# A four-layer gated block on eight cores: when the expert weights' splits run, and in what order their weights are sent for

## What was changed

The order of the latent items is new on all four engines: ScalarE's splits and GpSimd's lows come later among the others, and TensorE takes pair 2's heads ahead of the first queries. Quads 0 to 3 are sent for between the query weights (quad 0 behind pair 3's, quad 1 behind pair 5's, quads 2 and 3 behind pair 7's), and the shared weights behind them. The tables that turn the keys have a transfer and a semaphore of their own. The mean of the absolute weights is one product by a constant matrix that holds the factor, and two columns that VectorE adds and bounds in one step. The lower bound of the greatest hidden entry is a constant column behind `hid`, taken in by the maximum, where a step of its own applied it. The rounding of `a_rnd` is a `tensor_scalar` with an immediate where a broadcast column was added. Three folds in place of one are copied ahead of the turned hidden entries. The arithmetic is otherwise the same.

```diff
+CONSTS_KEYS = CONSTS_EARLY + 2 * KT * DC
...
-PE_LATENT = (("heads", 0), ("heads", 1), ("spread", 0), ("queries", 0), ("queries", 1), ("rest_queries", 0),
-             ("rest_queries", 1), ("heads", 2), ("fold", 13), ("heads", 3), ("fold", 14), ("queries", 2),
-             ("rest_reduced", 0), ("queries", 3), ("reduced", 0), ("rest_queries", 2), ("rest_queries", 3), ("heads", 4),
-             ("reduced", 1), ("scores", 0), ("queries", 4), ("rest_reduced", 1), ("heads", 5), ("rest_queries", 4),
-             ("scores", 1), ("reduced", 2), ("fold", 15), ("rest_reduced", 2), ("heads", 6), ("scores", 2), ("turned", 0),
-             ("rest_reduced", 3), ("queries", 5), ("rest_queries", 5), ("reduced", 3), ("values", 0), ("scores", 3),
-             ("output", 0), ("turned", 1), ("rest_reduced", 4), ("queries", 6), ("heads", 7), ("rest_queries", 6),
-             ("reduced", 4), ("values", 1), ("reduced", 5), ("scores", 4), ("rest_reduced", 5), ("turned", 2),
-             ("queries", 7), ("rest_queries", 7), ("values", 2), ("reduced", 6), ("scores", 5), ("rest_reduced", 6),
-             ("output", 1), ("turned", 3), ("output", 2), ("rest_reduced", 7), ("reduced", 7), ("scores", 6), ("turned", 4),
-             ("scores", 7), ("values", 3), ("turned", 5), ("output", 3), ("values", 4), ("turned", 6), ("values", 5),
-             ("output", 4), ("turned", 7), ("output", 5), ("values", 6), ("values", 7), ("output", 6), ("output", 7))
-ACT_LATENT = (("heads", 0), ("heads", 1), ("split", 0), ("split", 1), ("heads", 2), ("fold", 13), ("split", 2), ("split", 3),
-              ("heads", 3), ("fold", 14), ("split", 4), ("reduced", 0), ("split", 5), ("heads", 4), ("split", 6),
-              ("split", 7), ("scores", 0), ("reduced", 1), ("heads", 5), ("split", 8), ("split", 9), ("scores", 1),
-              ("reduced", 2), ("fold", 15), ("heads", 6), ("scores", 2), ("reduced", 3), ("values", 0), ("scores", 3),
-              ("heads", 7), ("reduced", 4), ("values", 1), ("reduced", 5), ("scores", 4), ("values", 2), ("reduced", 6),
-              ("scores", 5), ("reduced", 7), ("scores", 6), ("values", 3), ("scores", 7), ("values", 4), ("values", 5),
-              ("values", 6), ("values", 7))
-POOL_LATENT = (("low", 0), ("queries", 0), ("low", 1), ("queries", 1), ("low", 2), ("low", 3), ("queries", 2), ("low", 4),
-               ("scaled", 0), ("queries", 3), ("low", 5), ("scaled", 1), ("queries", 4), ("low", 6), ("scaled", 2),
-               ("queries", 5), ("scaled", 3), ("low", 7), ("queries", 6), ("low", 8), ("low", 9), ("scaled", 4),
-               ("scaled", 5), ("scaled", 6), ("scaled", 7))
+PE_LATENT = (("heads", 0), ("heads", 1), ("spread", 0), ("heads", 2), ("queries", 0), ("queries", 1), ("rest_queries", 0),
+             ("rest_queries", 1), ("fold", 13), ("heads", 3), ("fold", 14), ("queries", 2), ("rest_queries", 2),
+             ("reduced", 0), ("rest_reduced", 0), ("heads", 4), ("queries", 3), ("rest_reduced", 1), ("scores", 0),
+             ("rest_queries", 3), ("reduced", 1), ("queries", 4), ("heads", 5), ("reduced", 2), ("scores", 1),
+             ("rest_queries", 4), ("rest_reduced", 2), ("heads", 6), ("reduced", 3), ("fold", 15), ("scores", 2),
+             ("rest_reduced", 3), ("turned", 0), ("queries", 5), ("rest_queries", 5), ("values", 0), ("reduced", 4),
+             ("scores", 3), ("rest_reduced", 4), ("turned", 1), ("queries", 6), ("rest_queries", 6), ("heads", 7),
+             ("scores", 4), ("rest_reduced", 5), ("turned", 2), ("queries", 7), ("rest_queries", 7), ("reduced", 5),
+             ("values", 1), ("scores", 5), ("output", 0), ("output", 1), ("turned", 3), ("rest_reduced", 6), ("reduced", 6),
+             ("reduced", 7), ("values", 2), ("scores", 6), ("rest_reduced", 7), ("turned", 4), ("scores", 7), ("values", 3),
+             ("turned", 5), ("output", 2), ("values", 4), ("output", 3), ("turned", 6), ("output", 4), ("values", 5),
+             ("turned", 7), ("output", 5), ("values", 6), ("values", 7), ("output", 6), ("output", 7))
+ACT_LATENT = (("heads", 0), ("heads", 1), ("heads", 2), ("fold", 13), ("heads", 3), ("fold", 14), ("reduced", 0),
+              ("heads", 4), ("reduced", 1), ("scores", 0), ("split", 0), ("heads", 5), ("split", 1), ("split", 2),
+              ("reduced", 2), ("scores", 1), ("heads", 6), ("split", 3), ("fold", 15), ("split", 4), ("reduced", 3),
+              ("scores", 2), ("split", 5), ("values", 0), ("split", 6), ("split", 7), ("reduced", 4), ("scores", 3),
+              ("split", 8), ("split", 9), ("heads", 7), ("scores", 4), ("reduced", 5), ("values", 1), ("scores", 5),
+              ("reduced", 6), ("values", 2), ("reduced", 7), ("scores", 6), ("values", 3), ("scores", 7), ("values", 4),
+              ("values", 5), ("values", 6), ("values", 7))
+POOL_LATENT = (("queries", 0), ("queries", 1), ("queries", 2), ("queries", 3), ("scaled", 0), ("low", 0), ("queries", 4),
+               ("scaled", 1), ("low", 1), ("low", 2), ("scaled", 2), ("queries", 5), ("low", 3), ("scaled", 3),
+               ("queries", 6), ("scaled", 4), ("low", 4), ("low", 5), ("scaled", 5), ("low", 6), ("scaled", 6), ("low", 7),
+               ("scaled", 7), ("low", 8), ("low", 9))
 DVE_LATENT = (("queries", 0), ("queries", 1), ("queries", 2), ("scores", 0), ("queries", 3), ("sums", 0), ("scores", 1),
               ("queries", 4), ("sums", 1), ("scores", 2), ("turned", 0), ("queries", 5), ("sums", 2), ("scores", 3),
-              ("turned", 1), ("sums", 3), ("queries", 6), ("scores", 4), ("turned", 2), ("queries", 7), ("sums", 4),
+              ("turned", 1), ("queries", 6), ("sums", 3), ("scores", 4), ("turned", 2), ("sums", 4), ("queries", 7),
               ("scores", 5), ("turned", 3), ("sums", 5), ("scores", 6), ("turned", 4), ("scores", 7), ("sums", 6),
               ("turned", 5), ("sums", 7), ("turned", 6), ("turned", 7))
 
 FIRST_REDUCED = {p: min(("rest_reduced", "reduced"), key=lambda stage: PE_LATENT.index((stage, p))) for p in range(HP)}
+
+QUADS_BEHIND = ((), (), (), (0,), (), (1,), (), (2, 3))
...
-        spread = sb("spread", [P, P])
+        unround = sb("unround", [P, 1])
+        spread, mean_of = sb("spread", [P, P]), sb("mean_of", [P, P])
...
-            pre, hid = rsb("pre", [P, 2, HALF]), rsb("hid", [P, 2, HALF])
+            pre, hid_room = rsb("pre", [P, 2, HALF]), rsb("hid", [P, HID + 1])
+            hid = hid_room[:, 0:HID].rearrange("p (n h) -> p n h", n=2)
...
+            sp.dma_start(c_sb[:, CONSTS_EARLY:CONSTS_KEYS], consts[:, CONSTS_EARLY:CONSTS_KEYS]).then_inc(ck_in, 16)
             for p in range(4, HP):
                 fold_weights(p)
-            sp.dma_start(c_sb[:, CONSTS_EARLY:], consts[:, CONSTS_EARLY:]).then_inc(c2_in, 16)
+            sp.dma_start(c_sb[:, CONSTS_KEYS:], consts[:, CONSTS_KEYS:]).then_inc(c2_in, 16)
             for p in range(HP):
                 sp.dma_start(query_raw[:, p * QRW:(p + 1) * QRW], query_w[p]).then_inc(query_in[p], 16)
+                for q in QUADS_BEHIND[p]:
+                    sp.dma_start(quad(q), experts[q]).then_inc(e_in[q], 16)
             sp.dma_start(sh_sb[:], shared).then_inc(sh_in, 16)
             raw = range(OWN_QUADS, OWN_QUADS + RAW_QUADS)
-            for q in range(QUADS):
+            for q in range(OWN_QUADS, QUADS):
...
+            nc.gpsimd.memset(mean_of[:], 2.0 / (D * HID)).then_inc(ones_ready, 1)
...
-            g.wait_ge(c2_in, 16)
+            g.wait_ge(ck_in, 16)
...
-            copy_folds("h1", slice(0, 1))
+            copy_folds("h1", slice(0, 3))
             for n in range(2):
                 act.wait_ge(hT_turned, 2 * n + 2)
                 nc.scalar.activation(hqT[:, n, D:2 * D], bank[TURNED_BANK[2 * n + 1]][:, 0:D], ACT.Copy, bias=-ROUND
                                      ).then_inc(hqT_act, 1)
-            copy_folds("h1", slice(1, None))
+            copy_folds("h1", slice(3, None))
...
                 if n == 0:
                     pe.wait_ge(negmax_ready, QH)
                 else:
                     pe.wait_ge(w_scale_ready, 1)
-                for i in range(2):
-                    at = 2 * n + i
-                    last = nc.tensor.matmul(bank[2][:, n:n + 1], ones[:], w_abs[:, at:at + 1], start=(i == 0), stop=(i == 1))
-                last.then_inc(w_sum_ready, 1)
+                parts = slice(2 * n, 2 * n + 2)
+                nc.tensor.matmul(bank[2][:, parts], mean_of[:], w_abs[:, parts], start=True, stop=True).then_inc(w_sum_ready, 1)
...
-                own(nc.vector.tensor_scalar(w_mean[:, n:n + 1], bank[2][:, n:n + 1], 2.0 / (D * HID), TINY, ALU.mult, ALU.max))
+                own(nc.vector.tensor_scalar(w_mean[:, n:n + 1], bank[2][:, 2 * n:2 * n + 1], bank[2][:, 2 * n + 1:2 * n + 2], TINY,
+                                            ALU.add, ALU.max))
...
-            dve.wait_ge(unround_ready, 2)
-            nc.vector.scalar_tensor_tensor(out=a_rnd[:], in0=xn[:], scalar=ascale[:], in1=rounding[:].broadcast_to([P, D]),
```

(21 more changed lines are left out.)

## The computation

```python
x = x + tanh(g_xattn[0]) * _L0_xattn_ref(_layernorm(x), ctx, ctx, ...)   # causal attention, 16 heads of 16
x = x + tanh(g_ffn[0]) * _L0_ffn_ref(_layernorm(x), w1, b1, w2, b2)      # ternary weights, 8-bit activations
x = x + tanh(g_xattn[1]) * _L1_xattn_ref(_layernorm(x), ctx, ...)        # latent attention, below
x = x + tanh(g_ffn[1]) * _L1_ffn_ref(_layernorm(x), ...)                 # router, 64 experts, top 8, and a shared one

# _L1_xattn_ref: 16 heads
q_hk = (hidden_q @ Wq.T).reshape(Bv, Sv, H, K)
q_big = apply_rope(einsum('bshk,hkq->bshq', q_hk, w_kc_q))
kv_r = apply_rope(kv_c)
q_r = einsum('bshq,hqr->bhsr', q_big, W_qr)
k_r = einsum('bld,hdr->bhlr', kv_r, W_kr)
attn = softmax(einsum('bhsr,bhlr->bhsl', q_r, k_r))
ctx_c = einsum('bhsl,bld->bhsd', attn, kv_r)
ctx = einsum('bhsd,hkd->bhsk', ctx_c, w_kc_kv) ...
return ctx @ Wo.T

# _L0_ffn_ref: act_quant scales by 127 / max(|x|), weight_quant by 1 / mean(|w|), both bounded below by 1e-5
```

## The kernel as it stood

| what | value |
|---|---|
| time, median of 3 runs (all: 134.41, 135.12, 145.64) | 135.12 us |
| the profiled execution's own time | 134.51 us |
| its span, slowest core (all: 130.8 to 132.7) | 132.7 us |
| PE, PEld busy | 117.7 us (89%), 86.1 us (65%) |
| DVE, ACT, POOL busy | 84.0, 77.5, 54.1 us (63, 58, 41%) |
| mean granted TensorE clock of that core | 0.974 |
| DMA | 25.21 MB, mean 190 GB/s |

### One profiled run, no edit

The page is one execution under the profiler, slowest core; times in us unless marked ns, Lnnn a source line. Parts: engine busy times, 40 slices in busy tenths (PEclk is TensorE's granted clock), DMA queues, the critical chain, the costliest instruction groups (busy, mean ns, idle before and its releaser), DMA issues.

```text
span 132.7 us, 2615 instructions; the slowest of 8 cores (130.8 to 132.7 us)
## 1 busy us (share of the span) xinstructions
PE 117.7 (89%) x884; PEld 86.1 (65%) x884; DVE 84.0 (63%) x203; ACT 77.5 (58%) x191; POOL 54.1 (41%) x96
## 2 busy tenths in 40 slices
PE   6989899997989019999999969979999999999991
PEld 2345578644677019776786746758688888888880
DVE  0757978759837500378869966257559878878521
ACT  4257999969761056397444155239297677677230
POOL 5581989693330049878999835020000000000000
PEclk9999999999999965899999999999999999999999
DMA  3999999999999999999999995000000000000001
GB/s 111 147 310 294 316 328 311 359 309 310 329 318 338 311 350 356 330 331 274 281 307 346 348 325 200 4 0 2 5 2 0 0 0 5 0 0 0 0 0 40
DMA packets 6348, 25.21 MB, mean 190 GB/s; under 512 B 704, under 2 KB 1472, under 8 KB 6080
## 3 DMA queue, kind: packets, MB, share of 16 engines
q1 hardware_dynamic: 6048, 24.89, 59.1%
q10 hardware_dynamic: 288, 0.16, 0.4%
HBM read 24.92 MB, written 0.13 MB: 189 GB/s over the span
## 4 chain that ended last, share of the span: by engine, by line
PE 56%; SPq 19%; DMA 15%; DVE 4%; issue 2%; ACT 2%; ACTq 0%
PE pair_bank L1279 17%; DMA own_quads<-experts 15%; PE pair_bank L1304 10%; SPq L496 10%; SPq L483 5%; PE pair_bank L1127 4%; PE pair_bank L1197 3%; PE pair_bank L1144 3%; PE pair_bank L1224 3%; PE pair_bank L1209 3%; PE pair_bank L1293 3%; PE pair_bank L1233 2%; PE pair_bank L1172 2%; PE pair_bank L1151 2%; PE pair_bank L1179 1%
## 5 line engine op out<-in xcount | busy, mean ns | idle before, releaser
L1127 PE MATMUL pair_bank<-hT,query_raw 128*128 128x128 f32 x64 | 9.6, 300 | 6.6 <-ACT q_heads L801 6.0
L1127 PEld LDWEIGHTS pair_bank<-hT,query_raw 128*128 128x128 f32 x64 | 8.5, 208 | 7.6 <-issue 7.6
L1572 DVE TENSOR_TENSOR act_u<-silu,pair_bank 128x256 f32<-128x256 f32 x16 | 6.7, 421 | 8.9 <-ACT silu L854 8.1
L1507 DVE TENSOR_TENSOR own_cos<-pair_bank,c_sb 128x384 f32<-128x384 f32 x8 | 4.5, 558 | 12.3 <-PE pair_bank L1151 10.5
L793 ACT ACTIVATE probs_all<-pair_bank,lneg 128x256 f32<-128x256 f32 x16 | 7.5, 473 | 7.4 <-DVE lneg L1518 7.4
L854 ACT ACTIVATE silu<-pair_bank,rstd 128x256 f32<-128x256 f32 (+1 forms) x17 | 7.8, 467 | 6.8 <-PE pair_bank L1279 6.7
L946 PE MATMUL pair_bank<-filler 128*128 128x512 bf16 x25 | 8.6, 503 | 1.3 <-POOL filler L518 1.3
L640 POOL TENSOR_SCALAR probs_all<-probs_all,linv 128x256 f32<-128x256 f32 x16 | 7.5, 478 | 5.0 <-DVE linv L1524 5.0
L864 ACT COPY actT<-pair_bank 128x256 f32<-128x256 f32 x16 | 6.0, 376 | 4.5 <-PE pair_bank L1293 3.6
L423 POOL TENSOR_TENSOR own_low<-own_quads,w_high 128x256 fp32r<-128x256 f32 x12 | 8.4, 730 | 0.0
L720 ACT ACTIVATE probs_all<-masked,negmax 128x256 f32<-128x256 f32 x16 | 6.9, 499 | 1.9 <-DVE negmax L1379 1.7
(11 more groups left out here) (248 smaller groups left out, 327.8 us busy)
## 6 DMA issues: line engine op xcount, KB each, us to landing
fold_raw<-experts SPq DMA_DIRECT2D x6, 768.0 KB, 25.1
fold_raw<-fold_w SPq DMA_DIRECT2D x8, 512.0 KB, 16.9
query_raw<-query_w SPq DMA_DIRECT2D x8, 448.0 KB, 19.0
own_quads<-experts SPq DMA_DIRECT2D x4, 768.0 KB, 20.0
query_raw<-experts SPq DMA_DIRECT2D x4, 768.0 KB, 16.0
w_raw<-w SPq DMA_DIRECT2D x2, 1024.0 KB, 11.5
w_raw<-experts SPq DMA_DIRECT2D x2, 768.0 KB, 22.2
par<-params SPq DMA_DIRECT2D x1, 640.0 KB, 17.0
```

What stands on the lines that cost most here:

```text
L1127: last = nc.tensor.matmul(bank[heads_bank(p)][:, j * P:(j + 1) * P], wq[:, dk, j], hT[:, dk], start=(dk == 0), stop=(dk == KD - 1))
```

## Expected

The prediction took ScalarE's program order, not arithmetic, to hold up the start of layer 1's latent attention. From about 134.6 us, gains of 8.5, 0.2 and 0.2 less 1.6 for new gaps gave 127.3 us, range 125.3 to 130.3.

## On the chip

Change in run time: -3.2%.

The changed kernel took 130.41 us (median of 4 runs, 129.95 to 130.94), the kernel before 134.87 us beside it (134.41 to 145.64); the ratio is 0.968, with an interval of 0.961 to 0.975. The ratio leaves out runs in which one die was in a slower state, the 145.64 us of the kernel before among them. The change is faster by 4.5 us, not by the 7.3 us forecast, and the time lies 0.1 us above the range.

What follows compares the result with a forecast made beforehand.

Steps and rivals of the forecast that it cites:

- the removed stall: Start of layer 1's latent attention: ScalarE no longer waits for quad 0 before copying pair 2's heads; 6.0 + 2.5 = 8.5 us.
- small edits: One 128x1 VectorE step less, 0.2 us; single weight-sum product, plain rounding and earlier key tables, 0.2 us together.
- new gaps: Pair 0's chain through VectorE and GpSimd, formerly hidden by the stall, is bare now; 1.6 us set against the gain.
- 6.0 of idle: TensorE's 5.98 us idle, waiting for the copy of pair 2's heads before writing pair 3's, goes away.
- 2.5 of clock: Low TensorE clock behind the idle goes: about 2.1 us at 50 to 55 us, about 0.4 in the group from 49.27.
- The rival of the forecast: Moved quads delay query weights of pairs 4 to 7 by up to 4.8 us, low clock returns: about 135.5; no separate chance.

## Looking back

### Why the prediction was right in its direction and too large in its size

The forecast was 127.3 us: 8.5 us from the removed stall, 0.4 from small edits, less 1.6 for new gaps, from 134.6. The measured time is 130.41 us.

**What made the kernel faster: right, in mechanism and size.** Pair 2's heads stood ready, and ScalarE, which copies them, waited 7.4 us for quad 0's weights, because the split of that quad was the item ahead of the copy. TensorE idled 6.0 us and then worked at a low clock. With the four item orders of the change alone the kernel took 130.62 us beside 134.29 before. With the two halves of that one split then put back in front of the copy, it took 138.95. So within the new orders the place of the split is worth 8.3 us; the forecast had 6.0 of idle and 2.5 of clock, 8.5.

**The small edits: right as far as measured.** Forecast at 0.4 us. The changed kernel with four of GpSimd's subtractions moved took 127.04 us, and the same without the small edits and without the early transfers 127.58: 0.5 us for both together. The latent stage takes 41.4 us on every core of both, so the 0.5 us lie ahead of it. No run measured one edit alone.

**The new gaps: the step that failed.** The forecast set 1.6 us for new gaps, looked for them at the start of the stage, where pair 0's chain through VectorE and GpSimd had lost the cover of the stall, and put no loss of clock behind them, though it had charged 2.5 us of clock to the old stall. At the start TensorE did not wait: its products run without a break from 40 to 65 us. The gap came at the other end of the stage. The last pair's rotation is the only one whose sum VectorE forms itself, from two operands in SBUF, and in the new order GpSimd runs four subtractions in SBUF over that moment. The addition took 3.03 us in place of 0.56. VectorE's later items waited behind it; TensorE waited 1.81 and then 1.05 us, and six of eight cores lost clock. With these subtractions behind GpSimd's next scaling and nothing else changed, the kernel took 127.04 us in place of 130.41. That collision is the main cause of the miss: it cost 3.4 us by the medians, 2.8 by the ratios to the kernel before (0.968 and 0.9475), and 3.0 in the kernel that has the new orders alone (130.62 and 127.58). The forecast missed by 3.1.

**What the collision cost was clock.** The latent stage, from its first product of heads to its last of the output, shows it. What follows the stage takes 46.3 to 46.6 us on every core of every kernel profiled here, so what the stage gains or loses reaches the end, as the forecast had it. In the kernel before the stage takes 46.4 to 48.6 us. In the changed kernel it takes 41.9 us on the two cores that kept their clock (0.999), 43.5 on the two at 0.987 and 44.2 to 44.8 on the four at 0.973. With the subtractions moved it takes 41.4 on all eight. So the waiting by itself is worth 0.5 us, and the low clock behind it up to 2.9. The metric is the slowest core, so the cores that lost clock set it. Two cores of one program can wait alike and part there: TensorE waits 1.8 and 1.1 us on both core 0 and core 7, and the stretch of 70 to 75 us was granted 0.50 on the first and 1.00 on the second.

**Where the forecast's figure came back by luck.** With the subtractions moved the gain is 7.25 us (134.29 less 127.04), and 7.3 was forecast. But that sum contains the 1.6 us of gaps at the start, which are not there. Others of about that size are: in that kernel TensorE waits 1.7 us for GpSimd's scaling of late probabilities and 0.6 for a reduced query's copy, 2.3 us together, where the kernel before, beside its stall, waited 1.0. The new orders without the gain of the split's place show the same: the kernel of 138.95 us, which has the old stall in the new orders, is 4.5 us slower than the kernel before, which has it in the old ones; the collision accounts for about 3 of them.

**Could it have been read beforehand?** In part. The kernel before shows the same addition at 1.09 us for 128x384 elements, beside a product of that shape with one input in PSUM at 0.56, and it ended 0.41 us behind the last of four GpSimd subtractions that had started 2.1 us earlier (core 7):

```profile
72.27 2.79 POOL L423 TENSOR_TENSOR w_low<-w_raw,qk_high 128x256 fp32r<-128x256 f32 x4
72.64 0.56 DVE L1507 TENSOR_TENSOR own_cos<-pair_bank,c_sb 128x384 f32<-128x384 f32 x1
...
74.38 1.09 DVE L1514 TENSOR_TENSOR own_cos<-own_cos,partner_sin 128x384 f32<-128x384 f32 x1
```

It arrived near their end by chance, and paid 0.5 us. The new order of GpSimd's items, in the diff, puts lows 4 and 5 ahead of scaled 5, just when the last addition is due. The prediction read what the order took away and did not look for what now coincides.

The Trainium skill, "SBUF — State Buffer", section "Who interferes with whom", says that a VectorE instruction with two SBUF inputs contends with a GpSimd instruction that reads SBUF; its section "Summary: rules for kernel authors" says that the second of them to issue is blocked until the first finishes. The trace agrees in kind: 0.56 us free, 3.03 behind. In extent it differs: the addition began 0.16 us into the first of four back-to-back subtractions and ended 0.41 us behind the fourth, not behind the first, and the measurement decides.

**The rival of the forecast**, that the moved quads hold back the query weights of pairs 4 to 7 and the time comes to about 135.5, did not occur: TensorE shows no wait on a transfer in the latent stage of the changed kernel. Its own terms, 4.8 us of delay and 2.5 of clock on top of 127.3, add up to 134.6; no term accounts for the other 0.9 us of its 135.5. The early transfers were not needed for the main gain either. Alone, with the old orders, they took the kernel to 132.08 us, since the quads' landings then come early enough to turn ScalarE's one wait of 7.4 us into three of 1.6 to 2.9 on core 0.

### What to carry to other kernels

An engine with one program order is stalled by the first item in it whose data comes late: put a copy that another engine waits for ahead of work that waits for a transfer. Moving work in time means looking also for what it now runs beside: here long SBUF work of GpSimd over the one VectorE addition with both inputs in SBUF cost about 3 us, and moving one item gave them back. Price a new wait with the clock behind it: here 0.5 us came from the waiting and up to 2.9 us from the low clock on the slowest core.

### What the runs showed of the hardware

- VectorE's addition of two SBUF operands waited out GpSimd's whole back-to-back run, not one instruction: 0.56 us with none in the way, 1.66 with two subtractions of 0.7 us, 3.03 with four. It ended 0.41 to 0.42 us behind the last each time, a little less than the 0.56 us that it takes alone. VectorE's products with one input in PSUM kept their 0.55 to 0.56 us beside the same kind of subtractions (73.22 to 74.34 us in the kernel before, under subtractions from 72.27 to 75.06).
- TensorE's loss was a step, not a slope. Where the addition lasted 1.1 us longer than alone, TensorE waited 0.4 and 1.1 us in that stretch, all cores kept clocks of 0.999 or more and the kernel took 126.88 us (one run). Where it lasted 2.5 us longer, TensorE waited 1.8 and 1.1, and the stretch of 70 to 75 us was granted 0.50 on some cores, half of full speed, which is the 1.2 GHz of the two levels, and 1.00 on others with the same idle ahead of it (busy 2.14 us of 5 on core 0, 2.15 on core 7). No run shows what decides between the two kinds of cores. The Trainium skill, "TensorE: Matmul & The Clock Gate", section "What's actually happening", gives 1.2 and 2.4 GHz as the two states. The granted clocks of 0.50 and 1.00 agree: four products of one pair's scores just behind the idle take 1.22 us on core 0 and 0.70 on core 7.
